# Product order, maxima, raw-block transfers and partial sums in a four-layer graph network

### What does this kernel compute?

```python
# x: 4096 x 256 f32, adj: 4096 x 4096 of 0 and 1, symmetric, with ones on the diagonal
deg = maximum((adj != 0).sum(-1), 1)
for layer in 0..3:
    h = relu(layernorm(x))
    x = x + L[layer](h)

L0: A = adj + I; dinv = rsqrt(A.sum(1)); A = dinv A dinv
    leaky_relu(A @ concat(h[:2048] @ wr, h[2048:] @ wd) + bias, 0.01)
L1: dis = (adj.sum(1) + 1e-8) ** -0.5;  (dis adj dis @ h) @ W.T + b
L2: A = adj + I, d = A.sum(0) ** -0.5;  tanh((d A d @ h) @ W.T + b)
L3: dinv = rsqrt(deg);  relu((dinv (adj + I) dinv @ h + h) @ W + b)
```

### Which lines change?

- Every step begins with product 4 (bank 3) and not with product 3 (bank 2); the projection of the step before moves into it.
- The maxima across partitions, of the input weights and of the later weights and degrees, are made by TensorE (a transpose, VectorE's reduction along the row, and a matmul that broadcasts it) and no longer by GpSimd's `partition_all_reduce`. TensorE waits for the scale made of them before it pools chunk 3.
- The raw blocks are sent by SP's queue, and GpSimd removes the first diagonals before it loads partial sums.
- For chunks 3 to 7 VectorE adds the partial sums as it reads the accumulators from PSUM; ScalarE's copy and GpSimd's addition of these chunks are gone.
- The diagonals of layer 3 are made in the step before, ahead of that step's third low part.

```diff
-ORDER = (3, 4, 7, 2, 1, 5, 6)
+ORDER = (4, 3, 7, 2, 1, 5, 6)
...
 # SP
-                if k == 1:
+                if k == 2:
                     sp.dma_start(x_pairs[:, 1], x_in_pairs[1]).then_inc(x_pair_in[1], 16)
...
+            def spill_raw(c):
+                sp.wait_ge(diag_removed, 2 * c + 2)
+                sp.dma_start(s_dram[3 - 1, c], quarter(c, 0, 0)).then_inc(spilled[3, c], 16)
+                sp.dma_start(s_dram[4 - 1, c], quarter(c, 1, 1)).then_inc(spilled[4, c], 16)
+                for b, (side, half) in enumerate(((0, 1), (1, 0))):
+                    sp.dma_start(raw_dram[c, b], quarter(c, side, half)).then_inc(raw_spilled[c], 16)
+            spill_raw(0)
             for i in range(NC):
                 for s in range(2):
...
+                    if i == 0 and s == 0:
+                        spill_raw(1)
...
 # GpSimd
-            pool.wait_ge(wmax_part_made, 1)
-            pool.partition_all_reduce(wmax[:, 0:1], wmax_part[:, 0:1], P,
-                                      bass.bass_isa.ReduceOp.max).then_inc(wmax_made, 1)
...
-                    pool.wait_ge(maxes_part_made, 2)
-                    pool.partition_all_reduce(maxes[:, :], maxes_part[:, :], P, bass.bass_isa.ReduceOp.max) \
-                        .then_inc(maxes_made, 1)
...
-            def add_partials(ch):
-                pool.wait_ge(partial_loaded, 16 * partials_up_to(ch))
-                for c in range(KT):
-                    pool.wait_ge(pooled_made, 2 * ch + c + 1)
-                    if (ch, c) in first_left:
-                        at = pooledT[:, ch % 2, c, :]
-                        pool.tensor_tensor(at, at, partial_in[:, c, :], ALU.add).then_inc(partial_added, 1)
...
+            def load_behind(ch):
+                pool.wait_ge(pooled_added, 2 * (ch + 1 - STREAMED))
+                load_partials(ch + 1)
...
-            load_partials(STREAMED)
             for ch in range(STREAMED):
                 remove_diagonal(ch)
-                if ch == 1:
-                    spill_raw(0)
+            load_partials(STREAMED)
             rsqrt(0)
-            add_partials(3)
+            load_behind(3)
             remove_diagonal(3)
-            spill_raw(1)
...
 # TensorE
+            pe.wait_ge(wmax_part_made, 1)
+            nc.tensor.transpose(partial_bank[0:1, 0:P], wmax_part[:, 0:1], ident[:, :]).then_inc(wmax_turned, 1)
+            pe.wait_ge(power_made, 1)
+            pe.wait_ge(wmax_row_made, 1)
+            nc.tensor.matmul(wmax_all[:, :], power[0:1, :], maxes_row[0:1, 0:1], start=True, stop=True).then_inc(wmax_made, 1)
...
+                    if j == T - 2:
+                        pe.wait_ge(maxes_part_made, 2)
+                        nc.tensor.transpose(input_bank[0:4, 0:P], maxes_part[:, :], ident[:, :]).then_inc(maxes_turned, 1)
+            pe.wait_ge(maxes_diag_made, 1)
+            nc.tensor.matmul(maxes_all[:, :], power[0:4, :], maxes_diag[0:4, :], start=True, stop=True).then_inc(maxes_made, 1)
...
             def untranspose(ch):
-                pe.wait_ge(pooled_made, ch * 2 + 2)
-                if ch >= STREAMED:
-                    pe.wait_ge(partial_added, partials_up_to(ch))
+                if ch < STREAMED:
+                    pe.wait_ge(pooled_made, ch * 2 + 2)
+                else:
+                    pe.wait_ge(pooled_added, 2 * (ch + 1 - STREAMED))
...
                 if ch == STREAMED:
                     pe.wait_ge(partial_copied, len(units))
+                    pe.wait_ge(pooled_unit_made, 2)
...
                 if k == 6:
-                    pe.wait_ge(sum_copied, 3 * g_ + 1)
+                    pe.wait_ge(sum_copied, 3 * g_ + 2)
...
                 elif k == 4:
-                    pe.wait_ge(sum_copied, 3 * (g_ - 1) + 2)
+                    pe.wait_ge(sum_copied, 3 * (g_ - 1) + 1)
...
-                        if k == 3 or k == 6:
-                            product(layer, i, k, range(0, 9 if k == 3 else 11), True, False)
-                            if k == 3:
+                        if k in (ORDER[0], ORDER[6]):
+                            some = 9 if k == ORDER[0] else 11
+                            product(layer, i, k, range(0, some), True, False)
+                            if k == ORDER[0]:
                                 project(layer, i - 1, 1)
...
 # ScalarE: copy_pooled(3) to copy_pooled(7) are removed
+                copy_sum(g_, 4)
                 copy_sum(g_, 3)
-                copy_sum(g_, 4)
                 copy_sum(g_, 1)
...
 # VectorE
+            def fetch_pooled(ch):
+                dve.wait_ge(partial_loaded, 16 * partials_up_to(ch))
+                dve.wait_ge(y_done, ch - 1)
+                for c in range(KT):
+                    dve.wait_ge(acc_done, ch - (STREAMED - 1) + (c if ch == NCH - 1 else 0))
+                    V.tensor_tensor(pooledT[:, ch % 2, c, :], acc(ch)[c][:, :], partial_in[:, c, :], ALU.add) \
+                        .then_inc(pooled_added, 1)
             for b in range(NC - 1):
+                if b == 2:
+                    fetch_pooled(5)
                 scale(2 * b)
                 if b > 0:
                     t_both(b - 1)
+                if b == 1:
+                    fetch_pooled(4)
                 add_update(2 * b)
+                if b == 0:
+                    fetch_pooled(3)
                 scale(2 * b + 1)
                 norm_scales(2 * b)
+                if b == 2:
+                    fetch_pooled(6)
                 add_update(2 * b + 1)
                 t_upper(b)
                 norm_scales(2 * b + 1)
...
             t_both(NC - 2)
+            fetch_pooled(7)
             add_update(2 * NC - 2)
...
-                    if layer == 3 and i > 0:
-                        make_diags(i)
...
                     low(g_, 0, 0, sum_11)
+                    if layer == 3 and i < NC - 1:
+                        make_diags(i + 1)
                     low(g_, 1, 0, sum_21)
```

More of the change, by code:

```diff
@@ L205, in build @@
         deg = sb("deg", [P, T], F32)
-        deg_bits = sb("deg_bits", [P, T], I32)
         deg_odd = sb("deg_odd", [P, T], F32)
@@ L215, in build @@
         maxes_part = sb("maxes_part", [P, 4], F32)
-        maxes = sb("maxes", [P, 4], F32)
+        maxes_row = sb("maxes_row", [P, 1], F32)
+        maxes_diag = sb("maxes_diag", [P, 4], F32)
         w_unit = sb("w_unit", [P, 2, 3], F32)
@@ L221, in build @@
         radicand = sb("radicand", [P, CT], F32)
-        power = sb("power", [P, T], F32)
+        power = sb("power", [P, P], F32)
         tiny = sb("tiny", [P, 1], F32)
@@ L227, in build @@
         ln_bias = sb("ln_bias", [P, CT], F32)
-        newton_a = sb("newton_a", [P, T], F32)
-        newton_b = sb("newton_b", [P, T], F32)
+        newton_a = sb("newton_a", [P, 4], F32)
+        newton_b = sb("newton_b", [P, 4], F32)
+        deg_bits = deg_even[:, 1, :].bitcast(I32)
         bank = [ctx.enter_context(nc.psum_tensor(f"bank{k}", [P, CHUNK], F32)) for k in range(8)]
@@ L244, in build @@
         partial_bank, input_bank = bank[6], bank[7]
+        wmax_all = partial_bank[:, P:P + 1]
+        maxes_all = input_bank[:, P:P + 4]
         def columns(ch, j):
@@ L261, in build @@
         partial_loaded = sem("partial_loaded")
-        partial_added = sem("partial_added")
         partial_summed = sem("partial_summed")
@@ L267, in build @@
         wmax_part_made = sem("wmax_part_made")
+        wmax_turned = sem("wmax_turned")
+        wmax_row_made = sem("wmax_row_made")
         wmax_made = sem("wmax_made")
+        power_made = sem("power_made")
         diag_added = sem("diag_added")
@@ L280, in build @@
         maxes_part_made = sem("maxes_part_made")
+        maxes_turned = sem("maxes_turned")
+        maxes_diag_made = sem("maxes_diag_made")
         maxes_made = sem("maxes_made")
@@ L288, in build @@
         pooled_made = sem("pooled_made")
+        pooled_added = sem("pooled_added")
         conv_made = sem("conv_made")
@@ L468, in _ @@
             pool.memset(ident[:, :], 0.0).then_inc(pool_step, 1)
-            pool.memset(power[:, :], -0.5)
+            pool.memset(power[:, :], -0.5).then_inc(power_made, 1)
             pool.memset(tiny[:, :], TINY).then_inc(tiny_made, 1)
@@ L487, in _ @@
                     pool.wait_ge(deg_made, 1)
-                    pool.tensor_tensor(dinv[:, :], deg[:, :], power[:, :], ALU.pow).then_inc(dinv_made, 1)
-                    pool.wait_ge(maxes_part_made, 2)
-                    pool.partition_all_reduce(maxes[:, :], maxes_part[:, :], P, bass.bass_isa.ReduceOp.max) \
-                        .then_inc(maxes_made, 1)
+                    pool.tensor_tensor(dinv[:, :], deg[:, :], power[:, 0:T], ALU.pow).then_inc(dinv_made, 1)
                 for u in copied_behind[j]:
@@ L500, in load_partials @@
                         pool.dma_start(partial_in[:, c, :], partial_dram[u]).then_inc(partial_loaded, 16)
-            def add_partials(ch):
-                pool.wait_ge(partial_loaded, 16 * partials_up_to(ch))
```

(76 more changed lines are left out.)

### Where does the old version spend its time?

The page is one execution under the profiler, slowest core; times in us unless marked ns, Lnnn a source line. Parts: engine busy times, 40 slices in busy tenths (PEclk is TensorE's granted clock), DMA queues, the critical chain, the costliest instruction groups (busy, mean ns, idle before and its releaser), DMA issues.

```text
span 1001.1 us, 12340 instructions
## 1 busy us (share of the span) xinstructions
PE 928.1 (93%) x4832; PEld 468.8 (47%) x4832; DVE 515.8 (52%) x1208; ACT 322.3 (32%) x439; POOL 175.7 (18%) x202
## 2 busy tenths in 40 slices
PE   1789999999688999999999999999999989999896
PEld 1445555544344444454545454544454554544544
DVE  5555555536786766667656345463727250321314
ACT  5677777632443313122123122131403110100001
POOL 1011101026334101010111022121311122121100
PEclk9989999999798999999999999999999999999999
DMA  9999999946764584644272366453631546354421
GB/s 362 357 363 388 379 372 359 335 151 218 299 221 172 166 348 160 254 150 186 68 271 103 132 250 228 147 193 144 222 137 64 212 172 226 127 178 159 138 73 43
DMA packets 64826, 213.40 MB, mean 213 GB/s; under 512 B 4352, under 2 KB 43008, under 8 KB 44288
## 3 DMA queue, kind: packets, MB, share of 16 engines
q1 hardware_dynamic: 54752, 170.14, 47.4%
q0 software_dynamic: 6208, 38.80, 9.7%
q10 hardware_dynamic: 3808, 3.67, 1.1%
HBM read 159.65 MB, written 52.95 MB: 212 GB/s over the span
## 4 chain that ended last, share of the span: by engine, by line
PE 77%; DMA 7%; DVE 7%; issue 4%; ACT 3%; POOL 2%; SPq 0%; DVEq 0%; POOLq 0%; ACTq 0%
PE bank L791 57%; PE bank L655 11%; PE bank L741 6%; DMA arena<-in_adj 5%; ACT field L863 2%; PE bank L801 1%; DMA raw_blocks<-field 1%; PE bank L648 1%; DVE arena L1164 1%; DVE arena L1243 1%; DMA field<-s_slabs 1%; PE bank L639 1%; POOL dinv L488 1%; DVE arena L1178 0%; DVE stats L1023 0%
## 5 line engine op out<-in xcount | busy, mean ns | idle before, releaser
L791 PE MATMUL bank<-field 128*128 128x512 fp8e4 x2688 | 590.1, 379 | 10.9 <-DVE arena L1243 7.8
L791 PEld LDWEIGHTS bank<-field 128*128 128x128 f16 x2688 | 261.2, 98 | 319.1 <-issue 14.8
L655 PE MATMUL bank<-field 128*128 128x512 fp8e4 x1024 | 234.5, 388 | 0.0
L655 PEld LDWEIGHTS bank<-field 128*128 128x128 f16 x1024 | 102.4, 100 | 118.4 <-issue 9.9
L1243 DVE TENSOR_TENSOR arena<-bank,arena 128x512 f32<-128x512 f32 x48 | 33.2, 691 | 206.2 <-PE bank L801 99.5
L863 ACT ACTIVATE field<-arena,tiny 128x2048 fp8e4<-128x2048 f32 x64 | 127.9, 1999 | 32.6 <-DMA arena<-in_adj 32.4
L956 ACT ACTIVATE arena<-arena,pooled_unit 128x512 f16<-128x512 f32 x48 | 33.3, 718 | 179.3 <-DVE arena L1243 114.9
L950 ACT COPY arena<-bank 128x512 f32<-128x512 f32 x36 | 20.5, 586 | 214.9 <-PE bank L801 133.2
L916 ACT ACTIVATE arena<-arena,ln_bias,ln_scale 128x256 f32<-128x256 f32 x96 | 49.8, 589 | 77.1 <-DVE ln_bias L1192 71.3
L1248 DVE SCALAR_TENSOR_TENSOR arena<-arena,pooled_unit 128x512 f16<-128x512 f32 x48 | 36.0, 770 | 66.4 <-ACT arena L956 66.4
L741 PE MATMUL bank<-slots,arena 128*128 128x256 f16 x576 | 67.0, 273 | 1.0 <-DVE arena L1248 1.0
(11 more groups left out here) (109 smaller groups left out, 602.3 us busy)
## 6 DMA issues: line engine op xcount, KB each, us to landing
arena<-in_adj SPq DMA_DIRECT2D x64, 1024.0 KB, 7.0
field<-s_slabs SPq DMA_DIRECT2D x60, 1024.0 KB, 4.8
s_slabs<-field POOLq DMA_DIRECT2D x28, 1024.0 KB, 5.3
x_between_layers<-arena SPq DMA_DIRECT2D x24, 512.0 KB, 3.4
arena<-x_between_layers SPq DMA_DIRECT2D x24, 512.0 KB, 5.5
arena<-in_x SPq DMA_DIRECT2D x8, 512.0 KB, 4.3
raw_blocks<-field POOLq DMA_DIRECT2D x4, 1024.0 KB, 13.9
field<-raw_blocks SPq DMA_DIRECT2D x4, 1024.0 KB, 6.5
```

The costliest lines, as they stand in the source:

```text
L655: done = nc.tensor.matmul(bank_[:, :], g[:, j, s, c * P:(c + 1) * P], columns(ch, j), start=(first and s == 0), stop=(last and s == 1))
L791: done = nc.tensor.matmul(bank[BANK_OF[k]][:, :], t_at(layer, b)[:, T_PLACE[k], q, h, :], rhs[:, CHUNKS[layer - 1][b] * CT + q, :], start= ...
```

### How fast was the old version?

| What | Value |
|---|---|
| time, median of 3 runs | 1004.29 us (1003.66 to 1004.94) |
| profiled execution: time, span | 1002.93 us, 1001.1 us |
| TensorE matmul, busy | 928.1 us, 93% |
| VectorE, busy | 515.8 us, 52% |
| ScalarE, busy | 322.3 us, 32% |
| GpSimd, busy | 175.7 us, 18% |
| chain that ended last | PE 77%, DMA 7%, DVE 7%, issue 4%, ACT 3%, POOL 2% |

### What happened to the run time?

Faster: a run takes 3.1% less time than it did.

The changed kernel takes 973.7 us (median of 4 runs, 971.04 to 975.58) against 1004.62 us for the kernel before (4 runs, the three above among them): a ratio of 0.9691 (95% interval 0.9667 to 0.9716), 30.9 us less. The profiled execution took 971.04 us, its span is 969.2 us.

The account below looks back on a forecast made before the run. The prediction took TensorE's pauses at layer 0's pooled-chunk transposes, and its waits for product 6's bank and layer 3's diagonals, as the bounds; 13 + 7.8 + 5.4 = 26 us gained gave 978 us, range 968 to 988.

Parts of the forecast that it names:

- 13 us in layer 0: TensorE's four pauses at the transposes of pooled chunks, 18.3 us, shrink by 9 us, plus 4 us from slow matmuls.
- 7.8 us from the order of the products: From layer 1 on, beginning with product 4 in another bank removes TensorE's nine waits for the sum, 7.8 us.
- 5.4 us from the diagonals: In layer 3, making the diagonals one step earlier removes TensorE's wait for them, 5.4 us.
- a longer wait for the projection's low parts: After reordering, the projection's low parts hold the products for the 7.8 us; part of the 1006 us case.
- 4 us at chunk 4 and 4 us at chunk 7: In layer 0, about 4 us of TensorE's wait stays at each of these chunks, following VectorE's order.
- 1 us new for the maxima: A new wait of 1 us where TensorE needs the maxima, counted against layer 0's gain.
- slow matmuls behind the pauses: In layer 0, slow matmuls follow the 9.2 us and 4.8 us pauses; 4 us more gain from them.
- strongest way to a slower kernel: VectorE limits layer 0 with 7.0 us of additions, pauses stay, only 5.4 us gained: 1006 us; chance of slower 0.03.
- two causes in layer 0: ScalarE's copy with GpSimd's 3.57 us addition before the transposes, and VectorE standing behind the raw blocks' 13.06 us transfer.
- estimated 12 us: SP can start the raw blocks 12 us sooner, once diagonals are removed, since GpSimd has no reductions across partitions left.

### Why was the prediction right?

The forecast was 978 us, 26 us of gain from three terms: 13 us in layer 0, 7.8 us from the order of the products, 5.4 us from the diagonals. Measured are 30.9 us. All three mechanisms are the ones that work, and each was put back alone and cost its time again. The terms of the order and the diagonals were short; layer 0's came out near its size, but by two errors that nearly cancel.

**Main cause.** The gain is the removal of TensorE's pauses, at the transposes of layer 0's pooled chunks and between the steps of layers 1 to 3, in four parts. With product 3 first again the kernel takes 12.0 us more, 11.6 us of them behind layer 0: the largest part. With the partial sums added by GpSimd on ScalarE's copy again the pooling of layer 0 is 7.3 us longer. With GpSimd's reductions, load order and raw blocks as before it is 6.4 us longer. With layer 3's diagonals late again the stage behind layer 0 is 6.2 us longer. Together that is 31.5 us, and the profiled span is 31.9 us shorter.

**The order of the products: the mis-sized term.** It was taken from one wait row, 7.8 us in nine waits of 0.87 us, and gave 11.6 us. Two things were left out of it. TensorE also had 2.8 us of waits, without a named releaser, at the same place in the two passages between layers, which this row of the kernel before shows (waiter, releaser: us in total, times, longest us):

```profile
PE bank L791 <- issue: 2.8, 2, 1.9
```

They come back with product 3 first. And a wait row is shorter than what the wait costs: at the first passage the same 28 matmuls take 1.02 us longer with a wait of 0.87 us, 0.15 us more. The row counts from the modelled end of the last matmul, and in an unbroken stream the next one begins before that: one matmul's record lasts 379 ns on average, but 28 of them in a row take 6.21 us, about 0.22 us each. The Trainium skill, page "TensorE: Matmul & The Clock Gate", section "Single matmul latency", gives a constant of about 166 ns at the full clock beyond a matmul's columns, for a single bf16 matmul; this agrees with the 0.15 us. Against the gain stands what the prediction named as a danger, a longer wait for the projection's low parts: with product 4 first it is 0.7 us more, at one passage between layers. With 0.15 us for each of the ten passages whose wait is gone without another in its place, 7.8 + 2.8 + 10 x 0.15 - 0.7 = 11.4 us, against 11.6 us measured.

**The diagonals.** 5.4 us from the rows became 6.2 us when they were put back; the same three waits of 1.8 us stood in the trace. The wait row is a little short again.

**Layer 0.** 13 us were forecast: of four pauses of 18.3 us, at the transposes of pooled chunks 3, 4, 6 and 7, 4 us at chunk 4 and 4 us at chunk 7 should stay, with 1 us new for the maxima, which makes 9 us; and 4 us should come back from slow matmuls behind the pauses. The next rows show the stage from chunk 0's transposes to chunk 7's, of the kernel before and then of the changed one. The columns are: stretch, us, busy us of PE, PEld, DVE, ACT and POOL (instructions), granted clock, DMA share, GB/s.

```profile
225.54:321.27 95.73, 77.39 (x365) 38.32 (x364) 71.77 (x151) 37.59 (x62) 42.25 (x46) 0.91 0.64 233
```

```profile
224.58:305.23 80.65, 74.88 (x365) 36.76 (x363) 70.56 (x151) 32.66 (x51) 22.24 (x26) 0.98 0.72 267
```

TensorE's idle time fell from 18.3 to 5.8 us (1.90 us at chunk 4, 3.85 us at chunk 7), and the wait for the maxima, ahead of this stage, is 0.61 us: 12 us of pauses gone, not 9. The slow matmuls hardly came back. These are the stretches behind two pauses of the kernel before, and then those around the two of the changed one:

```profile
267.30:272.00 4.70, 4.61 (x16) 2.80 (x17) 2.66 (x8) 1.77 (x3) 3.27 (x4) 0.54 0.81 270
...
301.60:306.00 4.40, 4.32 (x15) 2.71 (x16) 0.78 (x3) 0.42 (x1) 3.26 (x4) 0.53 0.35 119
```

```profile
256.90:261.00 4.10, 4.10 (x15) 2.18 (x16) 4.00 (x13) 0.00 (x0) 3.13 (x4) 0.58 0.90 301
...
301.40:305.20 3.80, 0.00 (x0) 0.00 (x0) 3.72 (x7) 1.22 (x2) 0.00 (x0) 1.00 0.33 138
305.20:309.00 3.80, 3.77 (x14) 2.47 (x15) 3.06 (x10) 0.00 (x0) 0.56 (x1) 0.55 0.42 140
309.00:320.00 11.00, 11.00 (x53) 4.95 (x52) 7.20 (x21) 5.58 (x10) 2.99 (x4) 1.00 0.79 287
```

Behind the pauses of 9.21 and 4.81 us the granted clock was 0.54 and 0.53, mostly the 1.2 GHz level, which by these rows cost some 4.2 us. But behind the pauses that stayed it was 0.58 and 0.55, which cost 1.7 us each, 3.4 us together: 0.8 us came back, not 4. (TensorE's busy time says the same: 77.39 - 74.88 = 2.5 us less in the stage, minus the 1.7 us lost behind it.) So layer 0 gave 12 + 0.8 = 12.8 us. The 13 us were right by luck: the pauses shrank more than forecast, and the slow stretches stayed.

VectorE is busy for 3.72 of the 3.8 us for which TensorE is idle at chunk 7: there VectorE is what TensorE now waits for. The prediction's strongest way to a slower kernel was that VectorE, with ten more additions, limits layer 0 while the pauses stay; that came true at two of the four pauses only.

**Which pause had which cause.** The prediction named two causes in layer 0 and did not part them. Chunk 6's pause comes mostly from the copy and the addition: put back alone, they bring 5.97 us of it (4.81 us before, none in the changed kernel), because ScalarE reaches the copy late and GpSimd needs 2.48 us for the two additions that VectorE does in 1.28 us. The Trainium skill, page "GPSIMD Engine Reference", section "4.1 Engine selection", states about half of VectorE's speed for operations of two inputs; the traces agree. Chunk 4's pause comes mainly from VectorE standing at the raw blocks: with GpSimd's reductions, load order and raw blocks as before, and the additions left to VectorE, VectorE stands there for 7.08 us (4.71 us in the kernel before) and the pause is 8.78 us again (9.21 us before).

**Why the raw blocks were late.** The prediction had it that GpSimd comes to them sooner without its reductions, and estimated 12 us. The issue of the first two, of the kernel before and then of the changed one, came 14.6 us sooner:

```profile
239.28 1.05 POOL L532 DMA_DIRECT2D raw_blocks<-field  x2
```

```profile
224.65 2.25 SPq L436 DMA_DIRECT2D raw_blocks<-field  x2
```

The runs bear the reductions out as the reason: with them alone put back GpSimd is idle for 5.9 us before the second one and for 6.9 us behind it, the blocks are issued at 239.02 us, and the pooling of layer 0 is 7.7 us longer. There, though, what VectorE stands at is not the raw blocks but chunk 3's partial sums, which are loaded at the same time (9.9 us). Moving the blocks to SP's queue, the visible part of the change, matters little: sent by GpSimd's queue again, with the maxima left to TensorE, they are not late, and the pooling of layer 0 takes 81.5 us, where the changed kernel and the two that differ from it only in layers 1 to 3 took 80.7 to 81.6 us. The same section of the Trainium skill gives reductions along partitions to GpSimd; here TensorE and VectorE do them for 0.6 us of TensorE's time in that place, and the measurement decides.

**What stays open.** What fills the idle time around a reduction was not tried. It may be the reduction itself, since the profile's spans of GpSimd's custom instructions are rough. Code being loaded does not show: the two instruction queues moved the same 0.62 and 0.16 MB in the kernel before and in the changed one. The order of the partial loads and the diagonals was never put back without the reductions, so its own share is not known. Nor was the later load of x's second pair (`k == 2` in the diff) put back alone; it lies in the first stage, whose difference of 1 us is inside its scatter.

### What carries over to other kernels?

Before pricing a wait, add up every row of waits at the same place in the program, also those without a releaser, and expect a pause of a pipelined engine to cost a little more than its row says. A slow stretch can follow a pause that stays, also a short one, and has to be priced: here 1.90 us of pause were followed by 4.1 us at a clock of 0.58, while behind two pauses of 2.0 and 2.3 us in the kernel before the clock stayed at 1.00. When an engine off the critical path hands work to the one that limits, look at its idle time without a releaser too: a single operation there, with the idle time around it, can hold back a transfer that a third engine needs. If two accumulators share a bank, begin the next round with another one.

### What was not expected of the hardware?

A reduction across partitions on GpSimd shows 0.4 us of busy time in the profile, but stands, where the reductions alone are put back, between 5.9 us and 6.9 us of idle time that no semaphore explains; in all three profiles with the reductions such idle time is there (6.1 and 7.6 us in the kernel before), in none of the others. The first stage, bound by transfers at some 370 GB/s, took from 224.0 to 228.5 us in eight profiles of kernels that hardly differ in it, so a difference of 2 us between two profiles of it means nothing.
